# Operands of three attention steps and the maxima of one and a half made beside the projection, with the light path's first product in the last step

**Profile.** One profiled execution on the slowest core, in us unless ns is written; L12 is line 12 of the kernel. 1 busy time (PEld: TensorE's weight loads), 2 busy tenths in 40 slices (PEclk: granted clock), 3 DMA queues, 4 the chain that ended last, 5 costly groups with the idle time before them and its releaser, 6 DMA issues. The chain is left out here.

```text
span 782.1 us, 12444 instructions
## 1 busy us (share of the span) xinstructions
PE 693.7 (89%) x3987; PEld 302.8 (39%) x3987; DVE 548.9 (70%) x1562; ACT 403.5 (52%) x908; POOL 380.6 (49%) x774
## 2 busy tenths in 40 slices
PE   4875989788988979999899999999999989978996
PEld 2543545322322323333333333323332248755655
DVE  4644577768996997899999999999996012544401
ACT  2221222362765848678678778667767742212240
POOL 4426700335686774657777774544432241345313
PEclk9978999796999998999999999999999989989998
DMA  8749483585779976649879766735811415552112
GB/s 282 185 123 234 100 226 123 129 158 106 141 140 132 167 124 93 126 76 150 156 112 156 130 123 86 98 64 62 111 12 21 123 15 162 162 182 87 14 14 28
DMA packets 247057, 92.49 MB, mean 118 GB/s; under 512 B 212992, under 2 KB 232608, under 8 KB 243872
## 3 DMA queue, kind: packets, MB, share of 16 engines
q1 hardware_dynamic: 245456, 89.60, 58.7%
q0 software_dynamic: 1536, 2.10, 1.7%
HBM read 56.65 MB, written 35.01 MB: 117 GB/s over the span
## 5 line engine op out<-in xcount | busy, mean ns | idle before, releaser
L1223 DVE CUSTOM_DVE_ANT_0 ps<-ps,maskrow 128x640 f32<-128x640 f32 (+7 forms) x512 | 375.0, 780 | 45.3 <-PE ps L956 43.6
L829 ACT ACTIVATE strips<-ps 128x512 f32<-128x512 f32 (+1 forms) x608 | 310.5, 579 | 119.8 <-PE ps L976 113.9
L956 PE MATMUL ps<-QTk,QTq 96*128 96x512 bf16 (+3 forms) x768 | 191.6, 342 | 29.3 <-DVE mx L1223 22.6
L976 PE MATMUL ps<-QTq,QTk 99*128 99x512 bf16 (+3 forms) x768 | 188.7, 338 | 12.2 <-DMA QTq<-m_d 9.1
L994 PE MATMUL ps<-strips,vext 128*32 128x512 f32 (+3 forms) x1536 | 165.6, 508 | 1.0 <-POOL strips L1630 0.6
L956 PEld LDWEIGHTS ps<-QTk,QTq 96*128 96x128 bf16 x768 | 52.0, 99 | 191.3 <-DVE mx L1223 156.2
L976 PEld LDWEIGHTS ps<-QTq,QTk 99*128 99x128 bf16 x768 | 69.2, 100 | 98.6 <-ACT strips L829 42.3
L1630 POOL TENSOR_SCALAR_AFFINE_SELECT strips<-strips 128x512 f32<-128x512 f32 x128 | 78.9, 634 | 56.4 <-ACT strips L829 56.0
L924 PE MATMUL ps<-shared,xrT 128*128 128x384 f32 (+1 forms) x256 | 96.6, 516 | 0.0
L1223 DVE DVE_READ_ACCUMULATOR2_ANT mx<- 128x1 f32 x512 | 72.2, 141 | 0.0
L924 PEld LDWEIGHTS ps<-shared,xrT 128*128 128x128 f32 x256 | 49.4, 203 | 28.9 <-issue 5.5
(11 more groups left out here) (146 smaller groups left out, 677.2 us busy)
## 6 DMA issues: line engine op xcount, KB each, us to landing
qkv_d<-shared SPq DMA_DIRECT2D x32, 384.0 KB, 2.8
pieces_d<-pieces SPq DMA_DIRECT2D x64, 192.0 KB, 3.5
qk<-qkv_d SPq DMA_DIRECT2D x64, 128.0 KB, 3.8
QTq<-pieces_d SPq DMA_DIRECT2D x16, 384.0 KB, 5.0
QTk<-pieces_d SPq DMA_DIRECT2D x16, 384.0 KB, 7.6
vext<-qkv_d SPq DMA_DIRECT2D x16, 256.0 KB, 5.5
QTq<-pieces_d SPq DMA_DIRECT2D x16, 256.0 KB, 5.7
QTk<-pieces_d SPq DMA_DIRECT2D x16, 256.0 KB, 8.3
```

What stands on the lines that cost most here:

```text
L829: nc.scalar.activation(dst, src, ACT.Exp, scale=SCALE).then_inc(exp_done, 1)
L956: mm = pe.matmul(psM[:, s, at:at + n], QTq[0:W, f % 3, c * 1024 + qb * P:c * 1024 + (qb + 1) * P], QTk[0:W, f % 3, c * 1024 + k0:c * 1024 ...
L976: mm = pe.matmul(psE[:, (NE * q + j) % ES, k * n:(k + 1) * n], QTk[0:W + 3, q % 3, c * 1024 + kb * P:c * 1024 + (kb + 1) * P], QTq[0:W + 3 ...
L1223: ins = nc.vector.tensor_tensor_reduce(scores, scores, maskrow[:, 1024 - n:1024], 1.0, MASKED, ALU.add, ALU.max, mx[:, f % 2, 8 * c + qb:8 ...
```

**Timings so far.**

- time, median of 3 runs: 778.09 us (777.07 to 783.52)
- profiled execution: 783.78 us, span 782.1 us
- TensorE busy: 693.7 us (89%), mean granted clock 0.947
- VectorE busy: 548.9 us (70%)
- ScalarE busy: 403.5 us (52%)
- GpSimd busy: 380.6 us (49%)
- DMA, hardware queue q1: 89.60 MB, 58.7% of the time of 16 engines

**Reference program.**

```python
x = L0_attn_inputs                       # (4, 1024, 256)
xn = _layernorm(x)
# attention: 16 heads, causal
x = inputs @ W_qkv + b_qkv
x = x.reshape(Bv, HEADS, Sv, -1)
q, k, v = jnp.split(x, 3, axis=-1)
qk = jnp.einsum('bhse,bhte->bhst', q, k) * scale
attn = jax.nn.softmax(qk + mask, axis=-1)
sa = jnp.einsum('bhst,bhte->bhse', attn, v).reshape(Bv, Sv, -1)
return sa @ W_out + b_out
# ffn: light path for every token, heavy path for 256 routed tokens a batch
light_out = ffn(x, gamma_light, w1_light, b1_light, w2_light, b2_light)
sel_scores, sel_idx = coor_descent_route(x, routing_token, NUM_HEAVY)   # 50 iterations
routed = x[batch_range, sel_idx]
routed_out = ffn(routed, gamma_heavy, w1_heavy, b1_heavy, w2_heavy, b2_heavy) * sel_scores[..., None]
return light_out + heavy_out             # heavy_out: routed_out at sel_idx
```

**Patch.** The projection stage now makes the operands of steps 0, 1 and 2 (transposes after tiles 5, 10 and 15, the first piece's copy two tiles later) and takes two units of `C` at each tile from 13 on: the 24 units of step 0 and 14 of step 1. Row statistics are made earlier, and the maxima of step 0 are stored and loaded within this stage. The first product of the light path is made by eight units `L` in the ring of the attention stage, due in the last step; VectorE copies the result over the transposed input, where ScalarE reads it in the tail. The scheduler models transfers as one pipe in which each takes its turn, and its step is 28.0 in place of 29.0. The unused constant `blockones` is gone.

```diff
-FIRST = [("C", 0, c, u) for c in range(4) for u in range(NU)]
+
+EARLY, BEGUN = 3, 14
+FIRST = [("C", f, c, u) for f in range(2) for c in range(4) for u in range(NU)][:4 * NU + BEGUN]
+NL = 8
...
-STEP, PACE = 29.0, 31.0
+STEP, PACE = 28.0, 31.0
 SOON, LATER, BEHIND = 0.19, 13.7, 1.14
 OB = 1
-TENSOR = {"ST": 0.25}
-VECTOR = {"TP": 1.17, "MXT": 0.15, "OT": 0.65, "OREC": 0.18, "R": 0.36, "S": 0.8, "ST": 0.2, "SMAX": 1.2}
+TENSOR = {"ST": 0.25, "L": 1.75}
+VECTOR = {"TP": 1.17, "MXT": 0.15, "OT": 0.65, "OREC": 0.18, "R": 0.36, "S": 0.8, "ST": 0.2, "SMAX": 1.2, "L": 0.67}
 SCALAR = {"P1": 1.1, "RX": 0.5, "R": 0.25}
 GPSIMD = {"SPLIT": 5.5, "MAX": 1.2, "CAUSAL": 0.68, "RA": 1.6, "S": 2.9, "ROUTES": 1.8, "SA": 0.65}
-SYNC = {"LQK": 2.6, "LV": 0.6, "STORE": 1.9, "LOAD": 1.4, "LM": 3.2, "SA": 2.4, "S_OUT": 0.5, "S_IN": 3.0, "BULK": 4.0}
-LANDS = {"LQK": 7.0, "LV": 6.0, "STORE": 5.0, "LOAD": 8.0, "LM": 2.0, "SA": 5.0, "S_OUT": 2.5, "S_IN": 3.0, "BULK": 12.0}
+SYNC = {"LQK": 2.2, "LV": 0.6, "STORE": 2.2, "LOAD": 1.6, "MW": 1.7, "LM": 0.3, "SA": 2.4, "S_OUT": 0.5, "S_IN": 2.5, "BULK": 4.0}
+
+MOVES = {"LQK": 3.6, "LV": 2.8, "STORE": 3.4, "LOAD": 4.6, "MW": 0.2, "LM": 0.3, "SA": 2.8, "S_OUT": 0.3, "S_IN": 1.5, "BULK": 9.0}
+LANDS = 1.6
...
+        ("Tensor", "L"): [("L", n) for n in range(NL)],
+        ("Vector", "L"): [("L", n) for n in range(NL)],
...
+        if kind == "MW":
+            return after(("Pool", ("MAX", x[1])))
         if kind == "LM":
-            return after(("Pool", ("MAX", x[1])))
+            return done.get(("landed", ("MW", x[1])))
...
-        return 2 * PACE
+        return 13 * PACE
...
+        if kind == "L":
+            return STEP * (STEPS - 0.8 + 0.1 * x[1])
...
+        if engine == "Sync":
+            moved = max(moved, end) + MOVES[x[0]]
+            done["landed", x] = moved + LANDS
...
-    FRONT_FROM = NT // 2
-    LAST_BESIDE = NT - 4
-    cuts = [len(FIRST) * k // (LAST_BESIDE + 1 - FRONT_FROM) for k in range(LAST_BESIDE + 2 - FRONT_FROM)]
-    BESIDE = {FRONT_FROM + k: FIRST[cuts[k]:cuts[k + 1]] for k in range(LAST_BESIDE + 1 - FRONT_FROM)}
-    T_AT = {8: 0, 14: 1}
-
-    N_DCONST, N_CONST, N_FOLD = 7, 14, 5
+    FRONT_FROM = 13
+    BESIDE = {FRONT_FROM + k: FIRST[2 * k:2 * k + 2] for k in range(NT - FRONT_FROM)}
+    FIRST_DONE = FRONT_FROM + 2 * NU
+
+
+    T_AT = {5: 0, 10: 1, 15: 2}
+    P_AT = {t + 2: f for t, f in T_AT.items()}
+
+    N_DCONST, N_CONST, N_FOLD = 2, 14, 5
...
-                if t == 3:
-                    load_qk(0)
+                if t in (2, 6, 11, 16):
+                    load_qk((2, 6, 11, 16).index(t))
+                elif t in (4, 13):
+                    load_v(t // 10)
                 elif t == 5:
-                    load_v(0)
-                elif t == 6:
                     load_light()
-                elif t == 9:
-                    load_qk(1)
-                elif t == 10:
-                    store_pieces(0)
-                elif t in (11, 12):
-                    load_pieces(0, t - 11)
-                elif t == 15:
-                    load_v(1)
-                elif t == 16:
-                    store_pieces(1)
-                elif t == 18:
-                    load_qk(2)
-                elif t in (19, 20):
-                    load_pieces(1, t - 19)
+                elif t in (9, 15, 22):
+                    store_pieces((9, 15, 22).index(t))
+                elif t in (10, 17, 23):
+                    load_pieces((10, 17, 23).index(t), 0)
+                elif t in (12, 18, 24):
+                    load_pieces((12, 18, 24).index(t), 1)
+                elif t == FIRST_DONE + 3:
+                    store_m(0)
+                elif t == FIRST_DONE + 4:
+                    load_m(0)
...
-                if t in T_AT:
-                    first_piece(T_AT[t])
+                if t in P_AT:
+                    first_piece(P_AT[t])
...
+                s, at = place["L", 2 * i + u]
+                act.wait_ge(free[s], at + 1)
                 if not (isinstance(i, int) and i == 0):
 
                     act.wait_ge(o_ps, 8 * (i - 1) + 4 * u + 4)
-                nc.scalar.activation(hT[:, u, :], psG[:, u, :], ACT.Gelu, bias=b1l[:, 0:1]).then_inc(h_done, 1)
+                nc.scalar.activation(hT[:, u, :], xrT[:, 0, 512 * (2 * i + u):512 * (2 * i + u) + 512], ACT.Gelu, bias=b1l[:, 0:1]).then_inc(h_done, 1)
...
+                elif kind == "L":
+                    n = item[1]
+                    pe.wait_ge(fold_done, N_FOLD - 1)
+                    for k in range(KE):
+                        mm = pe.matmul(psM[:, s, 0:512], w1l[:, k, :], xrT[:, k, 512 * n:512 * n + 512],
+                                       start=(k == 0), stop=(k == KE - 1))
...
-                items = BESIDE.get(t, [])
+                items = BESIDE[t]
                 for h in range(2):
-                    if h < len(items):
-                        ring_item(items[h])
+                    ring_item(items[h])
                     project(t // 2, t % 2, h)
...
-            def light_hidden(i, u):
-
-                if isinstance(i, int) and i == 0:
-                    pe.wait_ge(exp_done, NE * NQ)
-                    if u == 1:
-                        pe.wait_ge(ot_done, 2 * NQ)
-                    pe.wait_ge(fold_done, N_FOLD - 1)
-                    pe.wait_ge(wd_in, 16 * 7)
-                else:
-                    pe.wait_ge(h_done, 2 * (i - 1) + u + 1)
-                for k in range(KE):
-                    mm = pe.matmul(psG[:, u, :], w1l[:, k, :], xrT[:, k, bass.ds(1024 * i + 512 * u, 512)],
-                                   start=(k == 0), stop=(k == KE - 1))
-                mm.then_inc(h_ps, 1)
-
-
-            light_hidden(0, 0)
-            light_hidden(0, 1)
...
+            for n in (8, 9):
+                stats(3, n)
+            later = {0: (10, 11), 1: (12, 13), 2: (14, 15), 3: (16, 17, 18), 4: (19, 20, 21), 5: (22, 23), 6: (24, 25, 26),
+                     7: (27, 28, 29), 8: (30, 31)}
+            for t in range(NT):
+                if t < FRONT_FROM:
+                    for g, (a, _) in enumerate(GROUPS):
+                        if t == a:
+
+                            dve.wait_ge(stat_done, ST * (g + 1))
+                    evacuate(t // 2, t % 2)
+                elif t == 16:
+                    dve.wait_ge(stat_done, ST * 5)
+                if t >= FRONT_FROM:
+                    _, f, c, u = BESIDE[t][0]
+                    largest(f, c, u)
+                    if t > FRONT_FROM:
+                        evacuate((t - 1) // 2, (t - 1) % 2)
+                    _, f, c, u = BESIDE[t][1]
+                    largest(f, c, u)
                 if t in T_AT:
                     rows_of(T_AT[t])
                 for n in later.get(t, ()):
                     stats(3 if n < 16 else 4, n)
-                if t in (0, 5, 13):
-                    invert({0: 2, 5: 3, 13: 4}[t])
-            dve.wait_ge(stat_done, ST * 5)
-
-            for t in range(FRONT_FROM, NT):
-                for k, item in enumerate(BESIDE.get(t, [None])):
-                    if item:
-                        largest(item[1], item[2], item[3])
-                    if k == 0:
-
-                        evacuate((t - 1) // 2, (t - 1) % 2)
-                if t == LAST_BESIDE + 1:
+                if t in (0, 3, 10):
+                    invert({0: 2, 3: 3, 10: 4}[t])
+                if t == FIRST_DONE:
                     largest_rows(0)
             evacuate(NT // 2 - 1, 1)
+
+            def light_rows(n):
+
+                s, at = place["L", n]
+                dve.wait_ge(full[s], at + 1)
+                nc.vector.tensor_copy(xrT[:, 0, 512 * n:512 * n + 512], psM[:, s, 0:512]).then_inc(free[s], 1)
...
             split(0)
             group(4)
+            split(1)
+            pool.wait_ge(piece_done, 6)
             pool.memset(QTk[W:W + 3, :, :].bitcast(I32), -0x407F4080).then_inc(one_rows, 1)
             pool.wait_ge(one_rows, 1)
 
...
                 pool.tensor_scalar(w1h[:, k, :], w1h[:, k, :], gh[:, k:k + 1], None, ALU.mult).then_inc(fold_done, 1)
 
             pool.wait_ge(dconst, N_DCONST)
-            split(1)
+            split(2)
```

More of the change, by code:

```diff
@@ L96, in schedule @@
     slots = []
+    moved = 0.0
     chains = {
-        ("Tensor", "C"): [("C", f, c, u) for f in range(1, STEPS) for c in range(4) for u in range(NU)],
+        ("Tensor", "C"): [("C", f, c, u) for f in range(1, STEPS) for c in range(4) for u in range(NU)][BEGUN:],
         ("Tensor", "E"): [("E", q, j) for q in range(STEPS) for j in range(NE)],
@@ L101, in schedule @@
         ("Tensor", "ST"): [("ST",)],
-        ("Scalar", "P1"): [("P1", f) for f in range(2, STEPS)],
+        ("Tensor", "L"): [("L", n) for n in range(NL)],
+        ("Vector", "L"): [("L", n) for n in range(NL)],
+        ("Scalar", "P1"): [("P1", f) for f in range(EARLY, STEPS)],
         ("Scalar", "E"): [("E", q, j) for q in range(STEPS) for j in range(NE)],
```

(70 more changed lines are left out.)

**Effect.** New time over old: 0.965, so faster.

The kernel takes 752.17 us (median of 4 runs, 750.39 to 753.16); before it took 777.88 us over the runs beside it. The ratio is 0.965, with a 95% interval of 0.9608 to 0.9692: 25.7 us less. The profiled execution took 752.27 us, with a span of 750.6 us.

The account below looks back on a forecast made before the run. It took TensorE as held by in-order ScalarE and VectorE before the loop, and as nearly always busy in the settled loop and last step. Terms 14 + 10 + 10 - 13 + 4 = 25 us off 778, about 753; predicted 754, 740 to 771.

Parts of the forecast that it names:

- The exponent products begin 14 us earlier: Before the attention loop: projection ends near 133 us and exponent products begin there at once, not at 147.08; 14 us gained.
- Start-up idling of 10 us goes, and fourteen units take 10 us of TensorE out of the loop: Attention loop: 10 us of TensorE idling removed between 150 and 300 us; fourteen maxima units moved out save 10 us more.
- The light products cost 13 us in the last step and save 4 in the tail: Light path's eight products move from tail to last attention step, where TensorE is busy: 13 us charged, 4 us credited.
- The way to 786 us: Slower case: VectorE waits for early loads, projection ends at 147, maxima limit loop, light products add 13 us; chance 0.05.

**Why the total was right and two of its terms were not.**

The forecast was 754 us, with a range of 740 to 771, and the kernel took 752.17. That the total came so near is luck: a gain that was not counted made up for one that did not come.

**The main cause.** The attention loop is 30.3 us shorter (485.7 to 455.5 us in the profiles). TensorE idles 13.0 us in it where it idled 34.8, and is busy 8.5 us less. Two things were changed at once. The operands of three steps and fourteen maxima units were moved into the projection stage, where VectorE had time for them; and the transfers were ordered so that TensorE no longer waits for the loads of the maxima. With the new stage and the scheduler's old order the kernel took 774.56 us, and TensorE idled 27.8 us in the loop, 14.9 of them for the maxima's loads; with the old stage and the new order 776.39 us and 25.6 us, 19.8 of them for VectorE's maxima; with both 752.17 us and 13.0 us. So each of the two alone cuts the idle time, by 7.0 and 9.2 us, and both together cut it by 21.8.

In time each alone gained only 4 and 2 us (the kernel before took 778.34 us beside them), but both of these kernels also make the light path's first product in the loop, most of it in the last step, which costs the whole change 10.6 us. If it costs as much there, which was not run, the two halves are worth an estimated 14 and 13 us alone and 37 together, some 10 more than their sum.

The busy time fell although the light products add 13.8 us to the loop (eight of 1.72) and the fourteen units take only an estimated 10 out of it: the other matmuls went faster, with a granted clock of 1.00 in the loop where it was 0.96. The forecast had no term for that.

**"The exponent products begin 14 us earlier": wrong.** The forecast put the end of the projection near 133 us and took the wait for step 0's operands as 5 us. The idling that it saw did go: TensorE's waits for normalised tiles in the projection stage fell from 28.2 to 10.3 us. But the wait for the operands was 16.50 us, and the first exponent product came at 150.82 us, 3.7 us later than before. The estimate looked at the engines that make the operands and not at the queue that carries them. SyncE issued the load for step 2's transpose from 56.87 us, over 5.29 us, and the last load of step 0's operands only at 63.08 us. With those two exchanged, that load was issued at 55.58 us, the wait was 12.80 us, the loop began and ended 5.3 and 5.4 us earlier, and the kernel took 745.27 us (0.9536 of the kernel before, in place of 0.965). Most of the wait remains. In that run the load's issuing ended at 57.23 us and TensorE resumed at 65.44, so 8.2 us of it lie between issue and landing; what would shorten that was not tried. The wait is 11.5 us over its estimate, and the start missed by 17.7 us; the other 6 us are not sized.

**"Start-up idling of 10 us goes, and fourteen units take 10 us of TensorE out of the loop": the right direction, with the idling mis-sized.** From 150 to 300 us TensorE idled 20.7 us before and 7.2 after, 13.4 less, and in the whole loop 21.8 less; the new order has its share in both. With the fourteen units alone put back into the loop the kernel took 770.83 us, 18.7 us more. In its profile the loop is 24.5 us longer: TensorE is busy 18.2 us more and idle 6.3 us more, since it waits 17.6 us for VectorE's maxima in place of 9.2. The units' own matmuls are an estimated 10 of the 18.2 us; the rest goes with a granted clock of 0.96 in the loop in place of 1.00. On VectorE, whose maxima cost 375.0 + 72.2 us for 384 units, 1.16 us each, the fourteen take 16.3 us. Which engine sets the price is not shown, as the scheduler made another order of the whole loop in that run. Beside the projection the units cost almost nothing: without them the first exponent product came 1.3 us earlier, and VectorE stood idle up to 5.62 us at a time for the stores of projected tiles. The idle time shows in the clock too: from 150 to 300 us the granted clock was 0.90 before and 0.99 after. The Trainium skill, in "TensorE: Matmul & The Clock Gate", part 1, says that the clock has two levels, 1.2 and 2.4 GHz, and that recent work of TensorE sets which is granted; the trace agrees, as the half tile of projection right behind the wait of 16.50 us took 2.72 us and the half tiles behind it 1.46 us, with a granted clock of 0.67 from 60 to 80 us.

**The new order: left out of the sum.** The forecast put the scheduler's new model of transfers at nothing. It is worth 22.4 us with the new stage (774.56 to 752.17). Moving the bulk load of the tail's weights away from the start of the loop, sending the modelled transfers through one pipe, and the rest (step, due times, storing the maxima ahead of loading them) brought it in steps: 769.92, 761.42 and 752.17 us. (The kernel before took 780.73 us beside the first two of these and 777.88 beside the third; as ratios, 0.986, 0.9742 and 0.965.) The runs do not size the three sharply, and the last two steps reorder the units of every engine, so the chance of one list schedule against another is not ruled out. What is shown is the wait behind it: 14.9, 8.9, 4.9 and 0.4 us for the maxima's loads. In the old order the bulk load entered SyncE's queue at 211 us, four transfers behind it took 8.61 us to issue where four had taken 2.17, and TensorE idled 6.15 us. With the bulk load late that wait was gone and the waits fell by 6.0 us in all; but the four transfers still took 6.49 us to issue, and a wait of 6.24 us near 365 us stayed, so the bulk load is one part of the loss. The Trainium skill, in "DMA: Bandwidth & Descriptors", section "Queues, rings and completion order", says that each DMA engine consumes the descriptors of a ring in ring order. No run here shows the rings; the trace shows that what SyncE issued behind the bulk load came late.

**"The light products cost 13 us in the last step and save 4 in the tail": right in the net.** The net of 9 us was 10.6 us: with those products back in the tail the kernel took 741.54 us. In the profiles both parts are smaller than forecast: the loop ended 8.5 us earlier and the tail took 2.0 us more. That gives 6.5 us, since the profiled execution of that run was 4.3 us slower than its median, so the parts are rough. In the tail the products had filled time in which TensorE waits: at the tail's first wait TensorE idles 6.37 us after the change, and 2.67 us with the products back in the tail. This part of the change is a loss.

**The way to 786 us** had the projection end as late as before, and it did, but not by the cause given: VectorE does not wait for the early loads, and TensorE waits for step 0's operands. Its other half, a loop still limited by the maxima, did not come true: TensorE's waits for VectorE's maxima in the loop fell from 18.2 to 9.2 us. (By the forecast's own terms this way ends at 778 + 13 - 4 = 787 us.)

**What to carry to other kernels.**

Price moved work in the stage that it leaves and in the stage where it lands, on every engine that it uses: fourteen units were worth 18.7 us out of the loop, more than the 10 us of TensorE that were counted, and cost 1.3 us beside the projection. Before counting an earlier start, follow the operand through the queue that carries it, entry by entry, and not only through the engines that make it. Work that fills idle time in a tail of waits is cheap there: eight products of 1.72 us made the tail only 2.0 us longer, and the loop 8.5 us longer once they were in a step in which TensorE had no idle time. When two parts of a change are tried one by one, take a third part that costs time out of both runs, or it hides what each of them gains.

**What the runs showed of the hardware.**

Issuing is not a fixed cost. In the run with the new stage and the old order, four transfers of `qk` took SyncE 2.17 us to issue at 199 us and 8.61 us behind the bulk load at 217 us. With the bulk load moved away they still took 6.49 us at that place, behind two loads of operands, and, in the run with step 0's operands loaded first, 8.43 us behind those loads at 57.84 us. What SyncE had to issue behind them waited as well. What sets the longer times was not tried.
